# Bias of g added by VectorE instead of an identity product, and first energies issued behind the value products from step 3 on

**Profile.** The page is one execution under the profiler, slowest core; times in us unless marked ns, Lnnn a source line. Parts: engine busy times, 40 slices in busy tenths (PEclk is TensorE's granted clock), DMA queues, the critical chain, the costliest instruction groups (busy, mean ns, idle before and its releaser), DMA issues.

```text
span 188.9 us, 3003 instructions; the slowest of 8 cores (185.7 to 188.9 us)
## 1 busy us (share of the span) xinstructions
PE 175.9 (93%) x1120; PEld 151.6 (80%) x1120; DVE 132.8 (70%) x224; ACT 109.2 (58%) x198; POOL 31.2 (17%) x59
## 2 busy tenths in 40 slices
PE   7699969999999989999999999998899999899991
PEld 2689969999999979999886847886457778688990
DVE  1367546557866698778547597898899898467462
ACT  4465354355566684394344586488998976745210
POOL 2000004000000000000020046100263352543400
PEclk9999997999999999999999999999999999999999
DMA  6999999999999996000000017000000000513313
GB/s 133 287 323 269 327 321 340 339 300 272 349 279 321 310 303 247 5 3 0 0 0 3 13 43 222 0 3 3 2 0 0 0 29 30 167 56 95 125 61 111
DMA packets 11518, 26.87 MB, mean 142 GB/s; under 512 B 1264, under 2 KB 2928, under 8 KB 11504
## 3 DMA queue, kind: packets, MB, share of 16 engines
q1 hardware_dynamic: 11504, 26.68, 45.2%
HBM read 24.32 MB, written 2.10 MB: 140 GB/s over the span
## 4 chain that ended last, share of the span: by engine, by line
PE 69%; DVE 12%; DMA 11%; ACT 4%; issue 2%; SPq 0%; DVEq 0%; ACTq 0%
DMA in_ring<-in_xT 11%; PE psum L616 10%; PE psum L618 9%; PE psum L617 9%; PE psum L636 7%; PE psum L637 5%; PE psum L638 5%; PE psum L882 4%; DVE nmax L1215 3%; PE psum L850 3%; PE psum L639 3%; PE psum L669 2%; PE psum L674 2%; DVE xT L1076 2%; DVE graw L1202 2%
## 5 line engine op out<-in xcount | busy, mean ns | idle before, releaser
L636 PE MATMUL psum<-xT 128*128 128x258 f32 x128 | 44.6, 349 | 4.5 <-DVE xT L1076 2.9
L1076 DVE TENSOR_TENSOR xT<-in_ring,xT 128x1024 fp32r<-128x1024 f32 x29 | 35.0, 1222 | 14.4 <-ACT xT L457 14.4
L637 PE MATMUL psum<-xT 128*128 128x258 f32 x128 | 37.1, 289 | 0.0
L638 PE MATMUL psum<-xT 128*128 128x258 f32 x128 | 36.9, 289 | 0.0
L457 ACT CAST xT<-in_ring 128x1024 fp32r<-128x1024 f32 x29 | 30.2, 1052 | 8.7 <-DMA in_ring<-in_xT 8.7
L636 PEld LDWEIGHTS psum<-xT 128*128 128x128 f32 x128 | 25.1, 196 | 6.7 <-DVE xT L1076 3.5
L639 PE MATMUL psum<-xT 128*128 128x130 f32 x128 | 29.3, 229 | 0.0
L397 POOL TENSOR_SCALAR pT<-expT 128x1024 fp32r<-128x1024 f32 x16 | 20.0, 1252 | 40.4 <-ACT expT L556 40.4
L637 PEld LDWEIGHTS psum<-xT 128*128 128x128 f32 x128 | 25.3, 198 | 0.1
L639 PEld LDWEIGHTS psum<-xT 128*128 128x128 f32 x128 | 25.0, 195 | 0.0
L638 PEld LDWEIGHTS psum<-xT 128*128 128x128 f32 x128 | 25.0, 195 | 0.0
(11 more groups left out here) (192 smaller groups left out, 333.7 us busy)
## 6 DMA issues: line engine op xcount, KB each, us to landing
in_ring<-in_xT SPq DMA_DIRECT2D x29, 512.0 KB, 11.7
xl<-in_x SPq DMA_DIRECT2D x8, 512.0 KB, 11.9
xadd<-in_x SPq DMA_DIRECT2D x4, 512.0 KB, 4.4
in_ring<-in_xT SPq DMA_DIRECT2D x6, 256.0 KB, 6.5
out_y<-ostage SPq DMA_DIRECT2D x6, 256.0 KB, 3.3
out_y<-ostage SPq DMA_DIRECT2D x4, 128.0 KB, 2.0
wgtT<-in_wgtT SPq DMA_DIRECT2D x1, 256.0 KB, 12.9
theta<-theta SPq DMA_DIRECT2D x4, 64.0 KB, 2.0
```

Source lines behind the costliest of these rows:

```text
L636: nc.tensor.matmul(gram_bank(b, GRAM_C)[:, 0:SYMW], own[:, 0:P], own[:, 0:SYMW], start=first, stop=last)
L637: nc.tensor.matmul(gram_bank(b, GRAM_A)[:, 0:SYMW], low[:, 0:P], own[:, 0:SYMW], start=first, stop=False)
L638: nc.tensor.matmul(gram_bank(b, GRAM_B)[:, 0:SYMW], low[:, P:2 * P], own[:, 0:SYMW], start=first, stop=last)
L1076: tt(xT_lo(n), xt_in[:, n % XRING], xT_hi(n), ALU.subtract).then_inc(tr_lo, 1)
```

**Starting point.**

| | before |
|---|---|
| median of 3 runs | 188.23 us (188.17 to 191.15) |
| the profiled execution's own time | 190.38 us |
| its span on the slowest core (core 3) | 188.9 us (cores 185.7 to 188.9) |
| PE busy | 175.9 us (93%) |
| DVE busy | 132.8 us (70%) |
| ACT busy | 109.2 us (58%) |
| POOL busy | 31.2 us (17%) |
| chain that ended last | PE 69%, DVE 12%, DMA 11%, ACT 4%, issue 2% |

**Reference program.**

```python
# layer 0, xf = x.reshape(b, c, n), n = 4096
theta_x = einsum('ic,bcn->bni', theta_w, xf) + theta_b
phi_x = einsum('ic,bcn->bin', phi_w, xf) + phi_b[None, :, None]
g_x = einsum('ic,bcn->bni', g_w, xf) + g_b          # the bias that the change moves
f = einsum('bni,bim->bnm', theta_x, phi_x) / n
y = einsum('bnm,bmi->bni', f, g_x)
wy = w_w . y + w_b;  x1 = batch_norm(wy) * gamma + beta + x
# layer 1
theta = conv1x1(x1, theta_w, theta_b)                # (n, 4096, 32)
phi = maxpool2(conv1x1(x1, phi_w, phi_b))            # (n, 32, 1024)
attention = softmax(einsum('nid,ndj->nij', theta, phi))
g = maxpool2(conv1x1(x1, g_w, g_b))                  # (n, 128, 1024)
out = conv1x1(einsum('ncj,nij->nci', g, attention), out_w, out_b)
return gamma * out + x1
```

**Patch.** Two edits. In SYM the third product, identity by bias row, is gone, and so is ScalarE's copy; VectorE reads the row out of PSUM and adds the bias in the same operation. In the attention loop the first energies of steps 0 to 2 stay ahead of `attend`, and those of steps 3 to 8 are issued behind it.

```diff
             def image_out(b, stage):
-                if stage == SYM:
-                    act.wait_ge(bias_row_mm, b + 1)
-                    nc.scalar.copy(gb_s[:], psum[:, 1, C:C + P]).then_inc(bias_row_out, 1)
-                elif stage == TEE:
+                if stage == TEE:
...
                     for k in range(KT):
                         nc.tensor.matmul(psum[:, 1, C:C + P], s1[:, b % 2, k, C:C + 1].to_broadcast([P, P]), wgtT_s[:, k, 0:DV],
-                                         start=(k == 0), stop=False)
-                    nc.tensor.matmul(psum[:, 1, C:C + P], ident[:], bgB_s[:], start=False, stop=True).then_inc(bias_row_mm, 1)
+                                         start=(k == 0), stop=(k == KT - 1)).then_inc(bias_row_mm, 1)
...
-                if s + AHEAD < NE:
+                if s + AHEAD < NE and s <= LAG:
                     energies1(s + AHEAD)
                 if s == NS - 2:
                     for h, m in ((0, 0), (0, 1), (1, 0)):
                         x1_last(h, m)
                 if LAG <= s < NS + LAG:
                     attend(s - LAG)
+                if s + AHEAD < NE and s > LAG:
+                    energies1(s + AHEAD)
...
                 if stage == SYM:
-                    ins = tt(e_s[:], psum[:, 0].rearrange("p (k n) -> p k n", k=KT), s1[:, b % 2, :, 0:C], ALU.add)
+                    tt(e_s[:], psum[:, 0].rearrange("p (k n) -> p k n", k=KT), s1[:, b % 2, :, 0:C], ALU.add).then_inc(mid_ev, 1)
+                    if b == 0:
+                        dve.wait_ge(consts, 16 * len(early_consts))
+                    dve.wait_ge(bias_row_mm, KT * (b + 1))
+                    tt(gb_s[:], psum[:, 1, C:C + P], bgB_s[:], ALU.add).then_inc(bias_row_out, 1)
+                    return
```

**Predicted.** The prediction took TensorE to bound the kernel where the change acts. From 188.2 us, less 0.7 us for the identity products, plus 0.1 us for the reordering, it came to 187.6 us, range 186.9 to 188.4 us.

**Outcome.** The kernel needs nearly the same time, 0.43% less.

| | before | after |
|---|---|---|
| median of 11 runs each | 188.54 us (188.17 to 191.15) | 187.74 us (187.32 to 188.22) |
| ratio after to before | | 0.9957, 95% interval 0.9943 to 0.997 |
| span of the slowest core, profiled | 188.9 us | 186.4 us |
| median span of the eight cores | 186.6 us | 185.6 us |
| PE busy, records | 175.9 us, 1120 | 173.7 us, 1112 |

A forecast was written before the change was run, and what follows sets the result against it.

The forecast's parts named there:

- small term: Attention loop: issuing first energies behind the value products wins nothing and loses 0 to 0.3 us, counted as 0.1 us.
- 0.9 us of products: SYM: four identity products leave TensorE's stream at 0.23 us each, making 0.9 us.
- The hidden addition: SYM: VectorE's four additions, perhaps 0.3 us each, should be hidden behind a Gram chunk or value product on TensorE.
- losses to VectorE or the loads: SYM: a little of the 0.9 us may be lost there, so 0.7 us was counted as gained.
- late maxima: Attention loop: VectorE runs about 1.2 us late from block 10's row maximum; 1.99 us of idle time takes it up.
- strongest way to a slower end: Attention loop: late maxima make TensorE wait at turned shift and first output convolution, again for later tiles; 1.4 us, 188.8 us.

**Why the prediction was right, and where its small term was wrong.**

**The main cause: four products by the identity left TensorE's stream, 0.22 us each.** The forecast was 187.6 us, from 0.9 us of products less a little, and the measured time is 187.74 us, ratio 0.9957 (0.9943 to 0.997). That the two are so close is in part luck: the forecast started from 188.23 us, a median of three, where the median of eleven is 188.54 us, and it had 0.6 us gained where 0.8 us were; the two misses nearly cancel. The cut points are the first record of the first SYM stage, and the filling products that keep TensorE busy at the head of the attention loop; times between them are medians of eight cores. With only the product and ScalarE's copy of the row replaced by VectorE's addition, the kernel took 0.9959 of its time before (0.9934 to 0.9983), and the stretch from the first SYM stage to the attention loop went from 103.20 to 102.36 us. With two more such products in each image, the same stretch grew by 1.80 us, 0.22 us for each of the eight. Taking away (0.84 us for four, 0.21 us each) and adding give nearly the same price, as is to be expected where the engine is the bound.

**What made it readable.** TensorE was busy 93% of the span, and between 30 and 94 us its products stood idle for VectorE for only 0.7 us, so an instruction less is time less. The forecast had 1.7 us there: it added the 1.0 us of the weight loads to the 0.7 us of the products, which are the same two waits. Its conclusion stands, with more room than it said. The price is the distance between ends, 73.49 less 73.26 us, and not the duration of the records, 0.39 us for the pair: the pair starts at 73.10 us, before the product ahead of it ends at 73.26 us.

**The hidden addition.** The forecast said that VectorE's additions would be covered by the Gram chunk or value product ahead of the stage that needs the row. They take 0.28 us each; with no addition at all, ScalarE's copy kept and the bias left out of the row, the stretch from the first SYM stage to the loop was 102.34 us, against 102.36 us with the additions. The 0.2 us that the forecast took off the 0.9 us for losses to VectorE or the loads was not lost: 0.88 us of the changed kernel's gain lie ahead of the loop.

**The step that failed: the order of the first energies was said to lose 0 to 0.3 us, and it won 0.07 us.** From the filling products to the end the kernel took 54.93 us before and 54.86 us after. The argument was that value products never waited for their inputs, so nothing could be won by issuing them earlier. That is so, but the wait to be won was that of the instruction moved back. A first energy is written over the one of two blocks earlier in PSUM, once ScalarE has taken that one's exponentials. Before, the first energy of block 12 (step 5) met the end of this work (146.68 us, weights in at 146.80 us, product at 146.83 us) and took 0.70 instead of 0.63 us. After, its weights are in 0.23 us ahead and it takes 0.64 us:

```profile
145.56 0.43 PEld L846 LDWEIGHTS psum<-phi,theta 96*128 96x128 f32 x2
145.79 0.64 PE L846 MATMUL psum<-phi,theta 96*128 96x512 f32 x2
```

Moving this block alone behind its step's value products brought 0.08 of the 0.12 us that the whole order had won when the second energies of step 6 start, and 0.05 of the 0.12 us won by the next turned shift (TensorE's transposes of a tile's shifts, at steps 2, 6 and 10 of the loop). The block after it, not moved, then came close behind ScalarE in its turn: weights in 0.08 us ahead, 0.65 us. From the filling products to the end that kernel took 54.86 us. With the whole reorder alone the stretches ahead of the loop did not move (59.90 and 43.31 us against 59.89 and 43.31), and the last one took 54.84 us. The ratio of 0.9998 (0.9959 to 1.0038) doesn't resolve such an amount; the medians of eight cores do, as the kernel before and the three others with the old order of the loop all took 54.93 us. In the profile of the kernel before, the idle time ahead of block 12's weights is put down to no engine; that it is the wait for ScalarE is read from the kernel's semaphore and from the times.

**What the late maxima did.** The reorder makes the row maxima of the moved blocks late. The forecast had VectorE's shift of the third tile 1.0 us later in the loop, still in time for TensorE, and VectorE's 1.99 us of idle time ahead of the last tile's shift taking up the delay. The shift came 0.70 us later, TensorE did not wait there, and the idle time is gone. But it went further than the forecast: the kernel after has a new wait of TensorE at step 10. The first value product of a new tile waits there for VectorE's output sum of an earlier one (L1177).

```profile
158.37 0.62 PE L878 MATMUL psum<-theta,phi 98*128 98x512 f32 x2
158.72 0.74 DVE L1177 SCALAR_TENSOR_TENSOR ostage<-psum,sm,xadd 128x512 f32<-128x512 f32 x1
159.61 0.48 PE L613 MATMUL psum<-pT,gT 128*128 128x512 f32 x1 [0.62 <-DVE ostage L1177]
159.77 1.09 ACT L553 ACTIVATE expT<-psum 128x512 f32<-128x512 f32 x2
...
160.85 0.40 PE L615 MATMUL psum<-pT,gT 128*128 128x512 f32 x1
161.08 0.60 PE L859 MATMUL psum<-ident,shift 128*2 128x128 f32 x4
```

It costs almost nothing, since the kernel before had one of 0.60 us at the same step, a few instructions later, at the turned shift:

```profile
162.33 1.09 ACT L556 ACTIVATE expT<-psum 128x512 f32<-128x512 f32 x2
...
163.56 0.60 PE L863 MATMUL psum<-ident,shift 128*2 128x128 f32 x4 [0.60 <-ACT expT L556]
```

Before, ScalarE sets the point of the turned shift: its exponentials of step 10 end at 163.42 us, and the transposes start at 163.56 us after a wait. After, the transposes follow the value products without a wait, 0.23 us behind the last of them (160.85 and 161.08 us), so the wait for the output sum ahead of these sets their place; ScalarE's exponentials ended 0.22 us earlier, at 160.86 us. It would have let the transposes start 0.08 us sooner, and 0.08 us is what the kernel loses here: the second energies of steps 7 to 10 start 0.15 us earlier in the loop than before, those of step 11 only 0.07 us. With the first energies issued still later, behind the output convolution, the wait for the output sum grew from 0.62 to 0.86 us, the turned shift at step 6 had to wait too, and the stretch from the filling products to the end took 55.53 us, 0.60 us more than before the change. So the strongest way to a slower end, which the forecast put at 1.4 us, is real, but it needs the first energies later still, and 0.60 us is what it cost there.

**What to carry to other kernels.**

Where TensorE is the bound, a bias brought in by an identity product costs its full place in the stream; give it to the engine that takes the row out of PSUM, if the consumer stands behind other TensorE work. Price a pipelined matmul by the distance between ends. When instructions are reordered, look for waits of those that move back as well as of those that move forward, and find the points where another engine sets the pace next. A wait in front of such a point can change its name and keep its size: here 0.60 us for ScalarE became 0.62 us for VectorE, and half of the 0.15 us gained ahead of it was lost.

**What the hardware showed beyond the forecast.**

GpSimd makes the high part of the exponentials (L397, which reads and writes SBUF) and VectorE the low part (L1232 before, L1235 after, two inputs in SBUF). GpSimd's were long in part in the kernel before already: five of 16 took over 1.3 us, the longest 1.77 us, begun 0.35 us behind one of VectorE's. With the late maxima it is eight, and now some of VectorE's are long too. Durations in ns, min, median and max of 16, first the kernel before, then the one after:

```profile
L1232 DVE TENSOR_TENSOR pT<-expT,pT x16: 1210/1226/1227, 136.5 to 179.5; 128x1024 fp32r<-128x1024 f32 x16
L397 POOL TENSOR_SCALAR pT<-expT x16: 1045/1053/1772, 135.4 to 178.4; 128x1024 fp32r<-128x1024 f32 x16
```
```profile
L1235 DVE TENSOR_TENSOR pT<-expT,pT x16: 1208/1222/2062, 134.1 to 177.0; 128x1024 fp32r<-128x1024 f32 x16
L397 POOL TENSOR_SCALAR pT<-expT x16: 1045/1294/1882, 133.0 to 175.9; 128x1024 fp32r<-128x1024 f32 x16
```

The longest one of VectorE in the timeline of the kernel after, and what VectorE did behind it:

```profile
154.41 1.05 POOL L397 TENSOR_SCALAR pT<-expT 128x1024 fp32r<-128x1024 f32 x1 [0.75 <-ACT expT L553]
154.47 2.06 DVE L1235 TENSOR_TENSOR pT<-expT,pT 128x1024 fp32r<-128x1024 f32 x1
156.45 1.21 DVE L1218 TENSOR_REDUCE nmax<-psum 128x1 f32<-128x1024 f32 x1
157.59 1.21 DVE L1235 TENSOR_TENSOR pT<-expT,pT 128x1024 fp32r<-128x1024 f32 x1
158.72 0.74 DVE L1177 SCALAR_TENSOR_TENSOR ostage<-psum,sm,xadd 128x512 f32<-128x512 f32 x1
```

VectorE's split began 0.06 us behind GpSimd's and took 0.84 us more than 1.22 us; GpSimd, having come first, took its usual 1.05 us. A second split took 1.75 us, so 1.4 us of VectorE's time in the loop went this way. The other order shows too: a GpSimd instruction (L397) that began at 143.25 us, 0.32 us behind a split, took 1.80 us. The Trainium skill, page "SBUF — State Buffer", section "Who interferes with whom", states that a VectorE instruction with two SBUF inputs contends with a GpSimd instruction that reads SBUF, that the shared port pair is an exclusive lock, and that issue order decides who blocks. The trace agrees: 0.84 us of a possible 0.99 us were added to the one that came second.

VectorE had no idle time from 148.74 us to the end of the output sum that TensorE waits for at step 10 (159.46 us). Without a wait the value product that stood at 159.61 us would have started at 158.84 us, 0.47 us behind the second energies of 158.37 us. By an estimate from these times the two stretched splits account for that wait. Without them the output sum would have ended at about 158.1 us, or at 158.4 us if the maximum of block 15 had then waited for its energies (ready at 155.26 us), and either is ahead of 158.84 us. ScalarE would then set the turned shift, at most 0.08 us sooner. No run here took the stretching away, so its cost at the end is not shown.
